# First attention: the maxima 12 steps ahead of the exponentials, and the first batch's rows on ScalarE's queue

## The chip, the cores and the metric

The kernel runs on one core of one Trainium2 chip. The metric is device time in microseconds of one execution. A core has TensorE (PE: matrix products and transpositions into PSUM), VectorE (DVE), ScalarE (ACT), GpSimd (POOL) and SyncE (SP); each engine works off its own list of instructions in order, and they meet at semaphores. DMAs are issued here by SP, and at one later place by ScalarE, each on a queue of its own; the transfers themselves run on 16 DMA engines.

## The reference, cut to what matters

Four blocks follow each other, each added to its input through a gate: a cross attention, a mixture of experts, an mLSTM attention, and a transformer block. The change lies in the first, which computes for 16 batches (of a query sequence of 256 and a key sequence of 256 positions, 16 heads of 8 features):

```python
q = _split_heads(jnp.einsum('bsf,of->bso', q_in, Wq) + bq)
k = _split_heads(jnp.einsum('bsf,of->bso', k_in, Wk) + bk)
v = _split_heads(jnp.einsum('bsf,of->bso', v_in, Wv) + bv)
scores = jnp.einsum('bhqd,bhkd->bhqk', q, k) * scale
attn = jax.nn.softmax(scores, axis=-1)
out = jnp.einsum('bhqk,bhkd->bhqd', attn, v)
...
x = x + jnp.tanh(g_xattn[0]) * _L0_xattn_ref(_layernorm(x, axis=-1), ctx_2048, ...)
```

The softmax is taken with its maxima subtracted.

## The kernel before, in words

`layer0_attention` (line 667) writes one list for each engine: `layer0_sp` (166), `layer0_pe` (262), `layer0_act` (382), `layer0_dve` (480), `layer0_pool` (628). All five walk through the same steps `t = 0 ... A_STEPS - 1`. A step is two heads, so a batch is `A_PAIRS = 8` steps and 16 batches are `A_LAST = 128`.

Each score product is made twice. The first time (`score_max`, line 291) serves the maxima alone: VectorE reduces each bank to negated maxima, `a_negmax` (line 547). The second time (`exponentials`, line 315) the stacked operand `a_qs` has three more rows, the negated maxima of the batch split into three bf16 parts, against rows of ones in `a_ks`; so the bank holds the scores less their maximum, and ScalarE takes the exponential (line 442). The second walk is `LEAD` steps behind the first: it works on step `n = t - LEAD`. `LEAD` is 8 + 6 = 14 before.

The maxima of batch b are complete at `t = 8 * (b + 1)` (`turned_at`). Then they go this way:

- TensorE transposes them into bank 7 (line 303), in the middle of the step.
- ScalarE copies the bank twice, as float32 and as bf16 (lines 434 and 435).
- GpSimd makes the second and third part (lines 642, 644, 646); then it splits two units of weights that are kept for a later stage (lines 650 and 652).
- SP issues three DMAs (`max_rows`, line 225) that lay the parts, 8 KB each, as rows into `a_qs`; the semaphore `max_in` tells of their landing.
- TensorE waits for `max_in` before the batch's first line 315, at `t = 8 * b + LEAD`.

In the steps where they are due, TensorE, ScalarE and VectorE also do: at even `n` the products with v (`times_v`, line 329), whose sums ScalarE copies (line 450); at odd `n` a transposition (line 339) and the division by the sums; at `n % 8 == 4` of each batch the output's transposition (line 348) with ScalarE's copy (line 471); one step later its projection (line 353), ScalarE's copy (line 477) and the addition to the residual (line 623). The output's transposition waits until the maxima of the batch two ahead have been copied, since both use bank 7.

SP's order is fixed as well. First come the loads, then for each of eight pairs of batches the stores of the q and k parts (line 181), and among them the first four stacks (lines 197 and 198: six DMAs of 192 KB that fill `a_qs` and `a_ks` for one batch). Only behind the last of these stores does SP begin its walk through the steps: at `t = 8 * (b + 1)` the rows of maxima of batch b (line 225), then the stores (line 212) of the kept weights split last, then loads (line 206) of the next ones into the same places, which wait for those stores to land; at `n % 8 == 7` the stack of the batch four ahead, once that place's products are done.

ScalarE takes the hyperbolic tangent of the gates at `n == -1` (line 465), with a load of its table.

The experts' stage begins with a transposition that waits for the last addition to the residual.

Of the kernel before, what the change touches and what calls it, by code (L numbers as in the profile page):

```python
# [24 lines left out]
DMA = 16  # L25
# [52 lines left out]
TERM_ROWS = len(QPART) * HD  # L78
MAX_ROWS = 3
# [3 lines left out]
A_PAIRS = HEADS // 2  # L83
# [1 line left out]
A_RING = 4  # L85
A_EXPS = 8
FIRST, ALL = 4, NB // 2
LEAD = A_PAIRS + 3 * A_PAIRS // 4
A_LAST = NB * A_PAIRS
A_STEPS = A_LAST + LEAD + 6  # L90
A_HALF = NB // 2
# [3 lines left out]
def pair_at(t, after):  # L95

    i, at = divmod(t - after, 2)
    return FIRST + i if at == 0 and 0 <= i < ALL - FIRST else None


def projection_bank(kind, i):

    return 2 + 3 * (i % 2) + "qkv".index(kind)


def turned_at(t):

    b, at = divmod(t - A_PAIRS, A_PAIRS)
    return b if at == 0 and 0 <= b < NB else None
# [56 lines left out]
def layer0_sp(k, m, s, ring):  # L166
# [17 lines left out]
    def stack(b):  # L184
        r, i = b % A_RING, b // 2
        flat = lambda t, first, count: t[first * HD:(first + count) * HD, :, :].rearrange("p h n -> p (h n)")
        parts_of = lambda n: units_of[n][b].rearrange("t (d h) n -> (t d) (h n)", d=HD)
        sp.wait_ge(ring["q_out"][i % A_SLOTS], 2 * len(STORED["q"]) * DMA * (i // A_SLOTS + 1))
        sp.wait_ge(ring["k_out"][i % A_SLOTS], 2 * len(STORED["k"]) * DMA * (i // A_SLOTS + 1))
        if b == 0:  # L190
            sp.wait_ge(s.ones, 1)
        elif b < A_RING:
            sp.wait_ge(s.ones_in, (A_RING - 1) * DMA)
        else:
            sp.wait_ge(s.exp_scores, (b - A_RING + 1) * HEADS)
        for t in range(3):
            sp.dma_start(flat(m.qs[r], 3 * t, 3), parts_of("q")).then_inc(ring["stack_in"][r], DMA)
            sp.dma_start(flat(m.ks[r], 3 * t, 3), parts_of("k")[t * HD:(t + 3) * HD, :]).then_inc(ring["stack_in"][r], DMA)
# [3 lines left out]
    def load_kept(u):  # L202
        r = u % KEPT_SLOTS
        if u >= KEPT_SLOTS:
            sp.wait_ge(ring["kept_out"][r], 2 * DMA * (u // KEPT_SLOTS))
        sp.dma_start(kept_places(k, u, units[u][0].shape)[0], units[u][0]).then_inc(ring["kept_in"][r], DMA)
# [7 lines left out]
    def kept(b):  # L214

        for u in kept_of(b - 1):
            store_kept(u)
        for u in kept_of(b + 1):
            load_kept(u)

    def max_rows(b):
        sp.wait_ge(s.max_split, b + 1)
        for part in range(MAX_ROWS):
            row = TERM_ROWS + part
            sp.dma_start(m.qs[b % A_RING][row:row + 1, :, :].rearrange("o h (q n) -> o (h q) n", q=2),
                         m.mparts[b % 2][:, part, :]).then_inc(ring["max_in"][b % A_RING], DMA)
# [17 lines left out]
    for t in range(A_STEPS):  # L244
        b = turned_at(t)
        if b is not None:
            max_rows(b)
            if b == 0:
                for u in range(KEPT_SLOTS):
                    load_kept(u)  # L250
            else:
                kept(b)
        n = t - LEAD
        if n >= 0 and n % A_PAIRS == A_PAIRS - 1 and n // A_PAIRS + A_RING < NB:
            stack(n // A_PAIRS + A_RING)
# [6 lines left out]
def layer0_pe(k, m, s, ring):  # L262
# [97 lines left out]
    for t in range(A_STEPS):  # L360
        n = t - LEAD
        for side in range(2):
# [19 lines left out]
def layer0_act(k, m, s, ring):  # L382
    act, banks = k.nc.scalar, k.banks

    def root(chunk):
        act.wait_ge(s.var, chunk + 1)
        act.activation(m.rstd[chunk][:, :], m.rstd[chunk][:, :], ACT.Sqrt).then_inc(s.root)

    def rounded(kind, i):
        n, r = "qk".index(kind), i % A_SLOTS  # L390
        bank = banks[projection_bank(kind, i)]
        act.wait_ge(s.qk_sums, 2 * i + n + 1)
        if i >= A_SLOTS:
            act.wait_ge(ring[f"{kind}_out"][r], 2 * len(STORED[kind]) * DMA * (i // A_SLOTS))
        act.activation(m.whole[r][:, n, :], bank[:, :], ACT.Identity, bias=m.bias[:, n:n + 1]).then_inc(s.qk_whole)
        act.activation(m.parts[r][:, n, 0, :], bank[:, :], ACT.Identity, bias=m.bias[:, n:n + 1]).then_inc(s.qk_rounded)

    def middle(kind, i):
        n, r = "qk".index(kind), i % A_SLOTS
        act.wait_ge(s.k_rest if n else s.q_rest, i + 1)  # L400
        act.copy(m.parts[r][:, n, 1, :], m.whole[r][:, n, :]).then_inc(s.k_middle if n else s.q_middle)

    def both_rounded(i):
        for kind in "qk":
            rounded(kind, i)
        if i % 2 and i // 2 + 1 < NCHUNK - 1:
            root(i // 2 + 1)
        if i == FIRST:
            root(NCHUNK - 1)

    def copy_v(i):
        act.wait_ge(s.v_sums, i + 1)
        act.wait_ge(s.v_copied, i)
        act.copy(m.vaug[:, 2 * i:2 * i + 2, :, :, 0:HD].rearrange("p b k h d -> p (b k) h d"),
                 banks[projection_bank("v", i)][:, :].rearrange("p (j h d) -> p j h d", j=4, h=HEADS)).then_inc(s.v_copied)

    def both_middles(i):
        for kind in "qk":
            middle(kind, i)
        if i >= FIRST:  # L420
            copy_v(i)

    root(0)
    act.wait_ge(s.weights_in, 5 * DMA)
    for i in range(FIRST):
        both_rounded(i)
        both_middles(i)

    def max_to_rows(b):
        i = b % 2  # L430
        act.wait_ge(s.max_turned, b + 1)
        if b >= 2:
            act.wait_ge(ring["max_in"][(b - 2) % A_RING], MAX_ROWS * DMA * ((b - 2) // A_RING + 1))
        act.copy(m.mrow[i][:, :], banks[7][0:32, 0:P])
        act.copy(m.mparts[i][:, 0, :], banks[7][0:32, 0:P]).then_inc(s.max_copied)

    def exponentials(b, h):
        at = b * HEADS + h
        act.wait_ge(s.exp_scores, at + 1)
        if at >= A_EXPS:  # L440
            act.wait_ge(s.weighted, (at - A_EXPS) // TILES + 1)
        act.activation(m.expo[at % A_EXPS][:, :, :].rearrange("p k q -> p (k q)"), banks[2 + h % 2][:, :], ACT.Exp,  # L442
                       scale=float(1 / np.sqrt(np.float32(P)))).then_inc(s.exped)

    def times_v(b, g):
        at = b * GROUPS + g
        act.wait_ge(s.weighted, at + 1)
        if at >= 2:
            act.wait_ge(s.turned_back, at - 1)
        act.copy(m.sumT[g % 2][:, :], banks[4 + g % 2][:, 0:POS]).then_inc(s.sums_copied)  # L450

    for t in range(A_STEPS):
        n = t - LEAD
        for side in range(2):
            if side and turned_at(t) is not None:
                max_to_rows(turned_at(t))
            if 0 <= n < A_LAST:
                exponentials(*divmod(2 * n + side, HEADS))
        if pair_at(t, 0) is not None:
            both_rounded(pair_at(t, 0))  # L460
        if pair_at(t, 1) is not None:
            both_middles(pair_at(t, 1))
        if n == -1:
            act.wait_ge(k.gates_in, DMA)
            act.activation(k.gates[:, :], k.gates[:, :], ACT.Tanh).then_inc(k.gates_ready)
        if n % 2 == 0 and 2 <= n < NB * A_PAIRS + 2:
            times_v(*divmod((n - 2) // 2, GROUPS))
        if n >= 12 and (n - 12) % A_PAIRS == 0:
            b = n // A_PAIRS - 1
            act.wait_ge(s.out_sums, b + 1)  # L470
            act.activation(m.outT[b % 2][:, :], banks[7][:, 0:POS], ACT.Identity, bias=m.bias[:, 2:3]).then_inc(s.out_turned)
        if n >= 13 and (n - 13) % A_PAIRS == 0:
            b = n // A_PAIRS - 1
            act.wait_ge(s.proj_sums, b + 1)
            if b >= 2:
                act.wait_ge(s.added, b - 1)
            act.activation(m.proj[b % 2][:, :], banks[7][:, 0:POS], ACT.Identity, bias=m.bias[:, 3:4]).then_inc(s.projected)


def layer0_dve(k, m, s, ring):  # L480
# [117 lines left out]
    for t in range(A_STEPS):  # L598
        n = t - LEAD
        for side in range(2):  # L600
# [66 lines left out]
def layer0_attention(k):  # L667
    with ExitStack() as stack:
        m, (s, ring) = layer0_memory(k, stack), layer0_semaphores(k)
        layer0_sp(k, m, s, ring)  # L670
        layer0_pe(k, m, s, ring)
        layer0_act(k, m, s, ring)
        layer0_dve(k, m, s, ring)
        layer0_pool(k, m, s, ring)
    return s, m.normed, ring["kept_out"]
# [2088 lines left out]
```

## Time and profile before

| | us |
|---|---|
| median of 3 runs (lowest to highest) | 1635.97 (1635.55 to 1641.28) |
| the profiled execution | 1636.16 |
| its span | 1634.8 |
| TensorE busy in the span | 1564.2 |
| first attention, from the first line 291 to the last line 623 | 31.3 to 302.6 |

Times in the profile are microseconds from the start of the span. A timeline row gives start, duration, engine, line, operation with output and inputs, and in brackets the idle time of the engine before it with what ended that. PE is busy with products, PEld with loading weights for them. PEclk is the granted clock of TensorE as a share of 2.4 GHz: 0.50 is 1.2 GHz. `SPq` and `ACTq` are DMA issues of SP and ScalarE. "To landing" is the time from the start of an issue until the transfer's semaphore is complete.

### The profile page before, as it was taken

How to read it: one execution, taken by the hardware profiler on the slowest of the kernel's cores; microseconds unless marked ns; L12 is line 12 of the kernel's file. 1: busy time of each engine (PE TensorE's matmuls, PEld its weight loads, DVE VectorE, ACT ScalarE, POOL GpSimd, SP SyncE). 2: the span in 40 equal slices, each digit the busy share in tenths (PEclk: the TensorE clock that was granted, in tenths of full speed). 3: DMA queues.
4: the chain of work that ended last, by engine and by line, in shares of the span. 5: the costliest groups of instructions: out<-in, count | busy, mean ns of one | idle time of the engine just before them, and what ended most of it. 6: DMA issues, size and time to landing. Idle time of an engine off the chain costs nothing.

```text
span 1634.8 us, 30450 instructions
## 1 busy us (share of the span) xinstructions
PE 1564.2 (96%) x10956; PEld 1252.0 (77%) x10956; DVE 1093.4 (67%) x2092; ACT 986.9 (60%) x2013; POOL 656.1 (40%) x582
## 2 busy tenths in 40 slices
PE   5699999799999999999999999899999999999999
PEld 3356665378888888888887456788888888888888
DVE  6778888478644446444445667988777877687665
ACT  4478888545433334433333767677787787787553
POOL 3333333133435333333333034676454457555100
PEclk8799999899999999999999999999999999999999
DMA  8867775254433434443430004344334444552320
GB/s 231 228 182 203 191 206 160 101 145 117 108 114 99 113 101 113 113 113 113 107 100 4 8 6 138 109 144 130 124 116 148 132 141 132 174 148 84 79 53 26
DMA packets 115783, 198.34 MB, mean 121 GB/s; under 512 B 17361, under 2 KB 64277, under 8 KB 112809
## 3 DMA queue, kind: packets, MB, share of 16 engines
q1 hardware_dynamic: 115538, 196.37, 41.7%
q8 instruction: 89, 1.46, 0.4%
q14 instruction: 60, 0.49, 0.1%
q10 hardware_dynamic: 96, 0.01, 0.0%
HBM read 167.64 MB, written 27.83 MB: 120 GB/s over the span
## 4 chain that ended last, share of the span: by engine, by line
PE 51%; issue 22%; POOL 13%; DVE 6%; ACT 4%; DMA 2%; SPq 1%; POOLq 0%; DVEq 0%; ACTq 0%
POOL e_hidden L1147 12%; PE bank L68 8%; PE bank L70 8%; PE bank L69 8%; PE bank L291 4%; PE bank L329 4%; PE bank L315 3%; PE bank L2195 3%; PE bank L2163 3%; PE bank L2185 1%; PE bank L1452 1%; PE bank L1451 1%; PE bank L1462 1%; ACT b_turned L2269 1%; PE bank L1471 1%
## 5 line engine op out<-in xcount | busy, mean ns | idle before, releaser
L1147 POOL TENSOR_TENSOR e_hidden<-e_gated,e_comb_wide 128x512 f32<-128x512 f32 x132 | 211.1, 1599 | 346.6 <-DVE e_gated L1112 326.8
L986 ACT CAST e_hidden_hi<-e_hidden 128x512 fp32r<-128x512 f32 x132 | 82.0, 621 | 318.2 <-POOL e_hidden L1147 318.2
L1103 DVE TENSOR_TENSOR e_hidden_lo<-e_hidden,e_hidden_hi 128x512 fp32r<-128x512 f32 x132 | 98.2, 744 | 212.8 <-ACT e_hidden_hi L986 212.8
L70 PE MATMUL bank<-e_x_hi,e_weights_lo 128*128 128x512 f32 x520 | 205.7, 396 | 0.0
L68 PE MATMUL bank<-e_x_hi,e_weights_hi 128*128 128x512 f32 x520 | 204.5, 393 | 0.7 <-ACT e_comb_rows L944 0.7
L69 PE MATMUL bank<-e_x_lo,e_weights_hi 128*128 128x512 f32 x520 | 204.4, 393 | 0.0
L2269 ACT ACTIVATE b_turned<-bank,b_swap_bias 64x512 f32<-64x512 f32 x256 | 174.9, 683 | 31.3 <-PE bank L70 27.0
L547 DVE TENSOR_REDUCE a_negmax<-bank 128x2 f32<-128x512 f32 x256 | 165.0, 684 | 38.6 <-PE bank L291 38.1
L442 ACT ACTIVATE a_exp<-bank 128x512 f32<-128x512 f32 x256 | 143.9, 596 | 25.5 <-PE bank L315 17.1
L2411 POOL TENSOR_TENSOR b_turned<-b_turned,b_rope_q 128x512 f32<-128x512 f32 x64 | 83.3, 1301 | 173.6 <-ACT b_turned L2269 173.6
L68 PE MATMUL bank<-e_weights_hi,e_hidden_hi 128*128 128x256 f32 (+1 forms) x528 | 147.8, 280 | 2.9 <-DVE e_hidden_lo L1103 2.9
L70 PE MATMUL bank<-e_weights_hi,e_hidden_lo 128*128 128x256 f32 (+1 forms) x528 | 149.0, 282 | 0.0
L69 PE MATMUL bank<-e_weights_lo,e_hidden_hi 128*128 128x256 f32 (+1 forms) x528 | 148.0, 280 | 0.0
L1112 DVE TENSOR_TENSOR e_gated<-e_silu,bank 128x512 f32<-128x512 f32 x132 | 90.6, 686 | 54.4 <-PE bank L70 41.9
L291 PE MATMUL bank<-a_ks,a_qs 72*128 72x256 bf16 x512 | 103.6, 287 | 11.7 <-DVE a_negmax L547 10.2
L70 PEld LDWEIGHTS bank<-e_x_hi,e_weights_lo 128*128 128x128 f32 x520 | 97.5, 188 | 21.6
L68 PEld LDWEIGHTS bank<-e_x_hi,e_weights_hi 128*128 128x128 f32 x520 | 98.1, 189 | 18.5 <-ACT e_comb_rows L944 1.0
L69 PEld LDWEIGHTS bank<-e_x_lo,e_weights_hi 128*128 128x128 f32 x520 | 97.6, 188 | 17.8
L2258 ACT ACTIVATE b_probs<-b_probs,b_peak 128x128 f32<-128x128 f32 x256 | 99.3, 392 | 16.1 <-DVE b_peak L2343 16.0
L68 PEld LDWEIGHTS bank<-e_weights_hi,e_hidden_hi 128*128 128x128 f32 (+1 forms) x528 | 99.1, 188 | 9.4 <-DVE e_hidden_lo L1103 3.7
L2359 DVE TENSOR_TENSOR b_straight<-b_straight,b_turned 128x512 f32<-128x512 f32 x128 | 105.3, 862 | 0.0
L68 PE MATMUL bank<-b_x_hi,b_qk_hi 128*128 128x512 f32 x256 | 101.5, 396 | 3.7 <-DVE b_straight L2327 3.6
(349 smaller groups left out, 4072.2 us busy)
## 6 DMA issues: line engine op xcount, KB each, us to landing
e_comb_wide<-e_combT SPq DMA_DIRECT2D x130, 256.0 KB, 4.1
e_raw<-in_e_weights SPq DMA_DIRECT2D x64, 384.0 KB, 4.6
b_qk_hi<-b_qk_parts SPq DMA_DIRECT2D x64, 256.0 KB, 2.7
b_qk_lo<-b_qk_parts SPq DMA_DIRECT2D x64, 256.0 KB, 3.1
a_qs<-a_q_parts SPq DMA_DIRECT2D x48, 192.0 KB
a_ks<-a_k_units SPq DMA_DIRECT2D x48, 192.0 KB
b_qk_parts<-columns SPq DMA_DIRECT2D x32, 256.0 KB, 2.7
b_vw_hi<-b_v_parts SPq DMA_DIRECT2D x16, 512.0 KB, 3.9
```

The lines of the kernel that those rows point to most:

```text
L68: pe.matmul(out, w_hi, x_hi, start=start, stop=False, skip_group_check=True)
L69: pe.matmul(out, w_hi, x_lo, start=False, stop=False, skip_group_check=True)
L70: return pe.matmul(out, w_lo, x_hi, start=False, stop=stop, skip_group_check=True)
L291: last = pe.matmul(bank[:, qb * POS:(qb + 1) * POS], m.qs[r][0:TERM_ROWS, h, qb * P:(qb + 1) * P], m.ks[r][0:TERM_ROWS, h, :], start=True, ...
L442: act.activation(m.expo[at % A_EXPS][:, :, :].rearrange("p k q -> p (k q)"), banks[2 + h % 2][:, :], ACT.Exp, scale=float(1 / np.sqrt(np.f ...
L547: dve.tensor_reduce(m.negmax[b % 2][:, h, :], banks[h % 2][:, :].rearrange("p (q n) -> p q n", q=2), AX.X, ALU.max, negate=True).then_inc( ...
L1103: dve.tensor_tensor(lo[rows, :], m.hidden[at % 2][rows, :], hi[rows, :].bitcast(F32), ALU.subtract).then_inc(s.hidden_lo)
L1112: dve.tensor_tensor(m.gated[i][rows, :], m.silu[i][rows, :], up[rows, :], ALU.mult).then_inc(s.gated)
L1147: pool.tensor_tensor(m.hidden[i][rows, :], m.gated[i][rows, :], m.comb_wide[u % E_RING][rows, chunk * BANK:(chunk + 1) * BANK], ALU.mult). ...
L2258: last = act.activation(w.probs[n % 3][:, b, :], w.probs[n % 3][:, b, :], ACT.Exp, bias=w.peak[i][:, b:b + 1], accum_out=w.total[i][:, b:b ...
L2269: last = act.activation(w.turned[i][dst:dst + half, which, :], banks[bank][src:src + half, :], ACT.Identity, bias=m.swap_bias[dst:dst + ha ...
L2359: dve.tensor_tensor(w.straight[n % 2][:, which, :], w.straight[n % 2][:, which, :], w.turned[n % 2][:, which, :], ALU.add).then_inc(s.rotated)
```

## The change

`LEAD` goes from 14 to 12, so line 315 follows line 291 of the same heads by 12 steps, and there are two steps less in all. And the rows of maxima of batch 0 are no longer issued by SP but by ScalarE, right behind its two copies, after a wait for GpSimd's split. SP's and TensorE's waits are otherwise the same.

```diff
-LEAD = A_PAIRS + 3 * A_PAIRS // 4
+LEAD = A_PAIRS + A_PAIRS // 2
...
         b = turned_at(t)
         if b is not None:
-            max_rows(b)
+            if b:
+                max_rows(b)
             if b == 0:
                 for u in range(KEPT_SLOTS):
                     load_kept(u)
...
         act.copy(m.mrow[i][:, :], banks[7][0:32, 0:P])
         act.copy(m.mparts[i][:, 0, :], banks[7][0:32, 0:P]).then_inc(s.max_copied)
+        if b == 0:
+            act.wait_ge(s.max_split, 1)
+            for part in range(MAX_ROWS):
+                row = TERM_ROWS + part
+                act.dma_start(m.qs[0][row:row + 1, :, :].rearrange("o h (q n) -> o (h q) n", q=2),
+                              m.mparts[0][:, part, :]).then_inc(ring["max_in"][0], DMA)
```

## Rows read from the trace of the kernel before

**Rows 1.** Page, part 1: TensorE, busy us (share of the span) x instructions.

```profile
PE 1564.2 (96%) x10956; PEld 1252.0 (77%) x10956; DVE 1093.4 (67%) x2092; ACT 986.9 (60%) x2013; POOL 656.1 (40%) x582
```

**Rows 2.** Busy times by stretch: PE, PEld, DVE, ACT, POOL, PEclk, DMA share, GB/s.

```profile
62.00:71.00 9.00, 6.66 (x24) 1.54 (x23) 8.42 (x15) 2.35 (x5) 2.26 (x4) 0.50 0.90 223
71.00:76.00 5.00, 0.37 (x3) 0.10 (x2) 0.90 (x2) 0.00 (x0) 0.00 (x0) 0.50 0.83 223
76.00:88.50 12.50, 12.50 (x73) 6.68 (x73) 6.62 (x11) 6.75 (x13) 8.44 (x11) 0.50 0.42 148
100.00:113.78 13.78, 13.78 (x143) 8.29 (x141) 11.77 (x26) 11.53 (x25) 4.75 (x8) 1.00 0.74 199
```

**Rows 3.** Chain of waits, 60 to 100 us: start, us, what.

```profile
67.36 3.31 SPq L181
...
73.03 2.83 DMA a_qs<-a_mparts
```

**Rows 4.** Timeline, 56 to 82 us: start, us, engine, line, operation [idle before].

```profile
63.43 1.28 ACT L465 ACT_TABLE_LOAD   x1
...
64.33 0.42 POOL L646 TENSOR_TENSOR a_mparts<-a_mrow,a_mparts 32x128 bf16<-32x128 f32 x1
...
67.88 1.21 PE L291 MATMUL bank<-a_ks,a_qs 72*128 72x256 bf16 x4 [0.19 <-DVE a_negmax L547]
...
75.90 0.61 PE L315 MATMUL bank<-a_qs,a_ks 75*128 75x256 bf16 x2 [4.63 <-DMA a_qs<-a_mparts]
```

**Rows 5.** Line 1332, the one place where ScalarE issues DMAs.

```profile
L1332 ACTq DMA_DIRECT2D context_log_first<-m_peak_parts x3: 592/611/691, 914.7 to 916.1; - x3
...
DMA to landing us min/median/max: 1.8/1.8/1.8
```

**Rows 6.** DMA issues from 64.1 to 65.1 us: KB each, median us to landing.

```profile
a_q_parts<-a_parts SPq DMA_DIRECT2D x2, 192.0 KB, 8.6
```

**Rows 7.** TensorE timeline, last batches, exponentials alone.

```profile
280.54 0.44 PE L348 MATMUL bank<-ident,a_outq 128*128 128x128 f32 x2
...
292.44 0.44 PE L348 MATMUL bank<-ident,a_outq 128*128 128x128 f32 x2
```

**Rows 8.** TensorE timeline, 109 to 128 us, batch 3 in mid-attention.

```profile
110.97 0.27 PE L303 MATMUL bank<-ident,a_negmax 128*32 128x128 f32 x1
...
117.71 0.38 PE L315 MATMUL bank<-a_qs,a_ks 75*128 75x256 bf16 x2
...
120.85 0.38 PE L315 MATMUL bank<-a_qs,a_ks 75*128 75x256 bf16 x2
```

**Rows 9.** Line 225, issues of batch 3; then landings of batches 7, 10, 13.

```profile
L225 SPq DMA_DIRECT2D a_qs<-a_mparts x3: 508/590/592, 113.1 to 114.3; - x3
...
DMA to landing us min/median/max: 3.3/3.3/3.5
...
DMA to landing us min/median/max: 6.4/6.6/6.8
...
DMA to landing us min/median/max: 4.1/4.3/4.4
```

**Rows 10.** Waits, 196 to 240 us: us in total, times, longest.

```profile
PEld bank L315 <- DMA a_qs<-a_mparts: 0.4, 1, 0.4
```

**Rows 11.** SP's timeline, 203 to 231 us.

```profile
203.04 1.57 SPq L206 DMA_DIRECT2D columns<-in_b_wv  x2
...
209.61 1.78 SPq L225 DMA_DIRECT2D a_qs<-a_mparts  x3
...
218.31 1.93 SPq L206 DMA_DIRECT2D columns<-in_b_wv  x2
...
230.96 1.66 SPq L206 DMA_DIRECT2D columns<-in_b_wo  x2
```

**Rows 12.** ScalarE timeline, a step with copies of maxima.

```profile
111.36 0.24 ACT L434 COPY a_mrow<-bank 32x128 f32<-32x128 f32 x1
...
112.51 0.37 ACT L450 COPY a_sumT<-bank 128x256 f32<-128x256 f32 x1 [0.26 <-PE bank L329]
```

## The prediction, made before the changed kernel was run

> **What bounds the kernel now.** I read the page first for the engine that is nearly full: TensorE is busy for 96% of the span [rows 1]. The change touches only the first attention, so I then read the busy times by stretch [rows 2]. From 100 us on one batch of eight steps takes 13.78 us, TensorE is busy in all of it at the full clock, and VectorE and ScalarE have some 2 us to spare: TensorE sets the pace there. From 71 to 76 us nothing computes: TensorE is busy for 0.37 us of 5. The chain of waits says why [rows 3]: SP's queue is at the last stores of the q and k parts, whose last issue alone holds it for 3.31 us; behind them come the three rows of maxima of batch 0, and the last of these lands 2.83 us after its issue. Only then the first score product with the maxima (line 315) starts, at 75.90, after a wait of 4.63 us [rows 4]. Those rows had been ready at 64.33 + 0.42 = 64.75 us [rows 4]: they lay 6 us in front of a queue.
>
> What follows hangs on this point without a gap: the next stage begins when the last batch's residual is added, so a microsecond won or lost in the attention is one of the whole span.
>
> **The change part by part.**
>
> *Batch 0's rows on ScalarE's queue.* ScalarE now waits, after its two copies, for the split (until 64.75 instead of 63.4) and then issues three DMAs. An issue on its queue took 0.61 us at the median elsewhere in this kernel, and the transfer 1.8 us with little else under way [rows 5]. So the third is issued at about 64.8 + 1.2 = 66.0. When it lands is the unknown. From below it is 1.8 us (67.8); from above 8.6 us, the landing of the stores that SP issued at the same moment [rows 6] (74.6). I take the 2.83 us that the same three rows needed on SP's queue among the same stores [rows 3], since those rows overtook stores issued just before them: 68.8. Behind the waiting ScalarE lie the tanh of the gates with its table load (1.28 us) [rows 4] and the first exponential; the issues end at 66.6, so table load and tanh end near 68.2, and the first exponential wants its bank at 69.4. That cover is 1.2 us; without it each further microsecond is lost in full. On SP's queue the three issues go, and the four first loads of kept weights move up by 3 us; VectorE's and TensorE's work there waits for none of them, so this costs nothing.
>
> *Lead of 12 steps.* TensorE now reaches the first line-315 product in step 12. Before, step 12 began at 67.88 [rows 4], with one score product ahead of it (0.4 us at the half clock): ready at 68.3. With rows at 68.8, line 315 starts at about 68.9 instead of 75.90: **7.0 us earlier** (7.6 at best, 1.2 if the rows take 8.6 us). But it starts at step 12 and not 14, so two more steps hold maxima and exponentials, and two fewer hold exponentials alone. The former cost 13.78 / 8 = 1.72 us each [rows 2]; the latter (292.44 - 280.54) / 8 = 1.49 [rows 7]. That is 2 x 0.23 = **0.5 us back**. The half clock costs the same in both kernels: from 76 to 88.5 the granted clock was 0.50 [rows 2] and is taken to rise as long after the start as before.
>
> *The maxima's way to the exponentials, per batch.* Its steps are the transposition (line 303), ScalarE's two copies, GpSimd's three, SP's three issues and the landing. In batch 3 line 303 runs at 110.97 and the batch's first line 315 at 120.85 [rows 8]: 9.88 us. Now this product takes the place of the one two steps sooner, at 117.71 [rows 8] (the output's transposition and projection move with the exponentials and stay inside): **6.74 us are left**. The way itself: SP's first issue is at 113.1, 2.15 us after line 303, the third at 114.3, 1.2 us later [rows 9]; so a landing of up to 6.74 - 3.35 = 3.4 us is hidden. Before it was 6.5, which the trace confirms: only batch 10 took longer (6.8) [rows 9], and it is the only one of the steady batches that waited, 0.4 us [rows 10]. Landings of batches 3 to 6 and 14, 15 are below the new limit and cost nothing. They pass it from batch 7 (3.5), peak in batch 10 (6.8) and are back to 4.4 in batch 13 [rows 9]. At the peak that is 6.8 - 3.4 = 3.4 us late.
>
> Does this add up over the seven batches? The rows land late because the next batch's stacked q and k lie ahead of them, and SP issues those only behind the loads of kept weights, which wait for stores that lie behind the rows before. Batch 10's rows were issued from 209.61 on, the third at 210.8, and landed at 210.8 + 6.8 = 217.6; the loads began at 203.04 before them, at 218.31 behind them and next at 230.96 [rows 9, 11]. That loop runs by itself, at 15.3 and 12.7 us a turn, whether TensorE waits or not. So TensorE falls back to the loop's schedule once, and a wait in batch 8 shortens those in 9 and 10: together the largest lateness, **3.4 us lost**. The lower bound is 2.4, as stacks of the early batches, which waited for exponentials, may now go up to 1 us sooner.
>
> *ScalarE's copies of the maxima* now fall into the step of the output's transposition. They hold ScalarE for some 0.3 us (two of 0.24 us, overlapped, from 111.36) and ScalarE is idle 0.26 us ahead of the sums' copy in the same step [rows 12]. Their old step gets the same time back. I take zero; were it not covered, 0.3 us x 15 batches = 4.5 us, and a gain of that size where they were is the other end. Bank 7 is free in time: the output's transposition follows the maxima's by a whole group of line 329.
>
> *Sum*: -7.0 + 0.5 + 3.4 = -3.1 us. The profiled execution took 1636.16 us (span 1634.8), so 1633.1; the median of the runs shown is 0.2 lower, so **1633 us**.
>
> **The rivals.**
>
> *The late rows add up (A, slower).* If the loads follow the rows' issue, and not their landing, each batch has the lateness of its own row: a triangle over batches 7 to 13 with the peak 3.4, some 3.4 x 7 / 2 = 11.8 us. Then -7.0 + 0.5 + 11.8 = +5.3: 1641.5. It decides as soon as waits total more than 6.5 us. For it: the stores that the loads wait for are themselves issued right behind the rows, so they cannot land before TensorE's maxima allow it. Against: around batch 10 they came 0.7 us after the landing [rows 9, 11].
>
> *Batch 0's rows stay behind the stores (B).* The change then does not do what it says. The third lands 8.6 us after its issue at 66.0, line 315 starts near 74.7, the gain shrinks to 1.2: -1.2 + 0.5 + 3.4 = +2.7, 1639. For it: the DMA engines were 0.90 busy from 62 to 71 us [rows 2]. Against: SP's rows were issued behind stores and landed 2.83 us later [rows 3]. The Trainium skill, "DMA: Bandwidth & Descriptors", section "Issuing engines are not separate DMA queues", says that DMAs of all issuing engines run on the same 16 engines and interleave, and that another queue saves issue time only. By that rule this rival would be likelier than I make it; here the issue time is itself the 6 us in question, so the rule leaves most of the gain.
>
> *The clock (C).* The half clock after the start lasted 12.6 us for five steps (75.90 to 88.5) that at full clock would take 5 x 1.72 = 8.6. The new start has no pause of 4.6 us ahead of it. If the higher level is granted at once, 4 us more are won: 1629. For it: the pause goes. Against: it was 0.50 from 62 us on, long before the pause [rows 2]. A second such stretch, after a wait in mid-attention, would cost the same 4 us.
>
> **How the numbers follow.** My forecast gets 0.52, A 0.22, B 0.13, C 0.13. The predicted time is that of the first. About 0.5% (8.2 us, so below 1627.8 or above 1644.2) is what a measurement of this kernel can tell from no change. To come out faster, C must meet rows that are hardly late: 0.06. To come out slower, A must meet B, or uncovered copies: 0.07. Same: 0.87. The range runs from C with little lateness, 1628, to just above A, 1642; beyond lie the combinations.
>
> **What would show it.** Right: the first line 315 starts near 69 us; line 225 counts 45 issues on SP and three stand on ScalarE's queue; TensorE waits for the rows of maxima in about three batches between 8 and 10, some 3.4 us in all; line 303 stays 13.78 us apart elsewhere; the last sums come about 3 us earlier. Wrong: waits for rows in six or seven batches and more than 6 us (A); a first start past 72 us (B); the clock row of the first 12 us above 0.5 (C). A steady batch longer than 13.78 us without a wait for rows would mean that ScalarE's copies were not covered.

## The result and the profile after: slower by 0.5%

| | before | after |
|---|---|---|
| median, us | 1636.2 (1635.55 to 1641.28, 6 runs) | 1646.14 (1643.83 to 1648.71, 6 runs) |
| ratio | 1 | 1.0054 (95% interval 1.0041 to 1.0068) |
| profiled execution / its span, us | 1636.16 / 1634.8 | 1648.1 / 1646.5 |
| line 303 (304 after) of batch 0, 2, 15, us | 62.59, 97.18, 276.24 | 63.88, 97.15, 289.82 |
| last residual addition starts, us | 302.08 | 313.11 |

The forecast was 1633 with a range of 1628 to 1642: the median lies above that range, and the kernel became slower where a small gain was forecast. From line 304 on, TensorE's lines carry a number one higher in the new kernel; ScalarE's, VectorE's and GpSimd's lines behind the new issue go up by seven.

The page's first part of the new kernel, beside [rows 1], shows TensorE with 4 us more of work and a span 12 us longer: most of the loss is waiting.

```profile
PE 1567.9 (95%) x10956; PEld 1257.2 (76%) x10956; DVE 1097.6 (67%) x2092; ACT 987.7 (60%) x2013; POOL 657.0 (40%) x582
```

The busy times by stretch (columns as in [rows 2]; 113.46 to 127.61 is one whole batch):

```profile
62.00:71.00 9.00, 5.07 (x17) 1.15 (x17) 7.94 (x14) 3.52 (x7) 2.26 (x4) 0.53 0.92 234
71.00:76.00 5.00, 1.49 (x8) 1.06 (x9) 0.42 (x1) 0.60 (x1) 0.00 (x0) 0.50 0.90 246
76.00:88.50 12.50, 12.50 (x101) 7.16 (x99) 8.85 (x17) 8.59 (x17) 7.19 (x10) 0.72 0.19 68
...
113.46:127.61 14.15, 13.87 (x144) 8.41 (x142) 12.14 (x26) 11.59 (x25) 4.82 (x8) 1.00 0.75 201
185.00:190.00 5.00, 4.72 (x46) 3.02 (x44) 4.78 (x9) 4.14 (x9) 3.76 (x5) 1.00 0.85 132
190.00:195.00 5.00, 0.65 (x4) 0.43 (x4) 1.12 (x4) 0.29 (x1) 0.00 (x0) 0.73 0.69 213
195.00:200.00 5.00, 5.00 (x36) 2.49 (x35) 2.19 (x4) 2.71 (x5) 0.00 (x0) 0.59 0.64 182
200.00:205.00 5.00, 5.00 (x57) 2.68 (x57) 4.24 (x9) 3.98 (x11) 0.62 (x2) 1.00 0.78 164
```

The pause from 71 to 76 us is still there. A batch takes 14.15 us and TensorE is idle for 0.28 of it, where it was never idle in 13.78 before. And from 190 to 195 TensorE almost stands still, after which it works at half clock (0.59 from 195 to 200) before it is back at 1.00.

**The start.** The chain of waits of the new kernel (start, us, what), beside [rows 3]:

```profile
65.61 0.42 POOL a_mparts L653
66.06 0.66 ACTq L441
66.75 0.61 ACTq L441
67.39 7.08 DMA a_qs<-a_mparts
74.51 0.61 PE bank L316 x2
```

The rows are issued 5.6 us sooner and land only 1.4 us sooner. In this execution all that precedes batch 0's line 304 happened 1.29 us later (line 303 or its counterpart starts at 61.4 to 64.2 us in the traces of all kernels here, whatever their edits), so the start counted from that line came 2.7 us sooner (10.63 us behind it, not 13.31).

**The steady batches.** VectorE's groups from 100 to 180 us (line, shapes, count, busy us and mean ns; the addition took 485 ns before), and the timeline around one addition:

```profile
L630 DVE SCALAR_TENSOR_TENSOR resid<-a_proj,gates,resid 128x256 f32<-128x256 f32 x6 | 5.6, 941 | 1.0 <-ACT a_proj L484 1.0
```

```profile
142.37 1.27 POOL L659 TENSOR_TENSOR columns<-columns 128x512 fp32r<-128x512 f32 x1
...
143.54 0.94 DVE L630 SCALAR_TENSOR_TENSOR resid<-a_proj,gates,resid 128x256 f32<-128x256 f32 x1 [0.16 <-ACT a_proj L484]
...
143.59 0.61 POOL L657 CAST columns<-columns 128x512 fp32r<-128x512 f32 x1
...
144.40 2.47 DVE L554 TENSOR_REDUCE a_negmax<-bank 128x2 f32<-128x512 f32 x4
...
145.13 0.39 PE L292 MATMUL bank<-a_ks,a_qs 72*128 72x256 bf16 x2 [0.28 <-DVE a_negmax L554]
```

The residual addition moved with the exponentials, two steps sooner against line 304, and there GpSimd is still splitting kept weights. The addition starts 0.10 us before the subtraction of line 659 ends, GpSimd's next conversion runs at its usual 0.61 us, and the addition takes 0.94 us. VectorE goes on with four reductions without a gap, 0.46 us later than it would have, and TensorE waits for the first. In the kernel before, the addition came 1.3 us behind the end of the splitting:

```profile
143.19 1.27 POOL L652 TENSOR_TENSOR columns<-columns 128x512 fp32r<-128x512 f32 x1
...
145.76 0.48 DVE L623 SCALAR_TENSOR_TENSOR resid<-a_proj,gates,resid 128x256 f32<-128x256 f32 x1 [0.16 <-ACT a_proj L477]
```

**The late rows.** The waits for rows of maxima up to 320 us (in total, times, longest), then line 225's issues of batch 8, and SP's timeline around them:

```profile
PE bank L316 <- DMA a_qs<-a_mparts: 11.4, 5, 4.7
```

```profile
L225 SPq DMA_DIRECT2D a_qs<-a_mparts x3: 514/591/1023, 185.1 to 186.7; - x3
...
DMA to landing us min/median/max: 6.4/7.6/7.7
```

```profile
176.71 1.55 SPq L206 DMA_DIRECT2D columns<-in_b_wv  x2
178.38 0.32 SPq L197 DMA_DIRECT2D a_qs<-a_q_parts  x1
...
180.60 0.36 SPq L198 DMA_DIRECT2D a_ks<-a_k_units  x1
185.08 2.21 SPq L225 DMA_DIRECT2D a_qs<-a_mparts  x3
187.34 2.05 SPq L212 DMA_DIRECT2D b_qk_parts<-columns  x4
195.09 1.57 SPq L206 DMA_DIRECT2D columns<-in_b_wv  x2
```

Without the start's 4.74 us, TensorE waited 6.67 us: 0.79, 4.35, 0.47 and 1.06 in batches 7, 8, 10 and 13. In batch 8 the rows lie behind the loads of kept weights and the six stacked transfers, and take 7.7 us. Line 304 then came 20.52 us after the one before: 14.15, the wait of 4.35, and 2.0 for the half clock behind it.

**The sum in the trace**, from the table: start and half clock up to batch 2's line 304, 33.27 us instead of 34.59: -1.3. From there to batch 15's line 304, 192.67 instead of 179.06: +13.6, of which 13 x 0.37 = 4.8 is the longer batch and 8.8 the late rows with their clock. From there to the last addition, 23.29 instead of 25.84: -2.55, the two steps that now lie earlier. Together +9.7, and +11.0 with the chance offset of 1.29. This is the account of one execution, 2 us slower than the median of the six; how late the rows were in the others is not known.

### The profile page after: what moved, and what is told of

It is laid out like the page before. It is cut to its first block, busy times and chain, and to the rows that moved or that the text cites. A ratio compares the mean times of both kernels' runs of the same rounds, so it can differ in the third digit from the quotient of the medians.

```text
span 1646.5 us, 30450 instructions
## 1 busy us (share of the span) xinstructions
PE 1567.9 (95%) x10956; PEld 1257.2 (76%) x10956; DVE 1097.6 (67%) x2092; ACT 987.7 (60%) x2013; POOL 657.0 (40%) x582
## 4 chain that ended last, share of the span: by engine, by line
PE 49%; issue 21%; POOL 13%; DVE 8%; ACT 4%; DMA 3%; SPq 1%; POOLq 0%; ACTq 0%; DVEq 0%
POOL e_hidden L1154 12%; PE bank L68 8%; PE bank L69 8%; PE bank L70 8%; PE bank L292 3%; PE bank L2202 3%; PE bank L2170 3%; PE bank L330 3%; PE bank L316 3%; DMA a_qs<-a_mparts 2%; PE bank L2192 1%; PE bank L1459 1%; PE bank L1458 1%; PE bank L1469 1%; ACT b_turned L2276 1%
## 5 line engine op out<-in xcount | busy, mean ns | idle before, releaser
L316 PE MATMUL bank<-a_qs,a_ks 75*128 75x256 bf16 x512 | 99.9, 279 | 12.1 <-DMA a_qs<-a_mparts 11.4
```

Source lines behind the costliest of these rows:

```text
L316: last = pe.matmul(bank[:, kb * POS:(kb + 1) * POS], m.ks[r][0:ROWS, h, kb * P:(kb + 1) * P], m.qs[r][0:ROWS, h, :], start=True, stop=True)
```

## The experiments

Ratios are to the kernel before on the same chip, with 95% intervals; times inside traces are counted from batch 0's line 303 where its chance offset matters.

**One part alone: the lead.** `LEAD = A_PAIRS + A_PAIRS // 2`, all rows on SP's queue.

> Only the lead of 12 steps; batch 0's rows of maxima stay on SP's queue. Theory: the start of line 315 stays near 75.9 us as before (SP's queue releases the rows), and the steady cost of the changed kernel stays whole: batches 14.15 us apart instead of 13.78, the residual's addition on VectorE 0.94 us instead of 0.48, waits for rows in the later batches of 5 to 8 us. So some 13 us slower than before, 1.5 to 4 us slower than the changed kernel: 1647 to 1650. Rival (ScalarE's queue is what hurts, by its waits or by slower landings): the lead alone is near the time before, 1636 to 1638.

Measured: 1642.57 us, 1.0043 (1.0029 to 1.0057): slower as expected, less than expected. The addition took 0.94 or 0.95 us and the batch 14.15, or more with a wait for rows, in all steady batches but two; in those two it took 0.48 us and the distances of line 303 were 13.85 and 13.77. The meeting had begun there as in the others, with 0.11 us of GpSimd's subtraction left, but the addition went ahead of the conversion, which took 0.89 us:

```profile
114.95 1.27 POOL L652 TENSOR_TENSOR columns<-columns 128x512 fp32r<-128x512 f32 x1
...
116.11 0.48 DVE L623 SCALAR_TENSOR_TENSOR resid<-a_proj,gates,resid 128x256 f32<-128x256 f32 x1 [0.16 <-ACT a_proj L477]
...
116.17 0.89 POOL L650 CAST columns<-columns 128x512 fp32r<-128x512 f32 x1
```

TensorE's waits for late rows were short in this execution (the longest 0.58 and 0.82 us, where 5 to 8 in all had been expected), and the first line 315 waited 8.33 us, as the rows landed no sooner than before. The harm is in the lead.

**The other part alone: ScalarE's queue.** Lead 14, batch 0's rows as in the change.

> Only batch 0's rows on ScalarE's queue; the lead stays 14. Theory: the rows land some 7 us after their issue, near 73 to 74.5 us, and line 315 starts 1.5 to 3 us earlier than before; batches stay 13.78 us apart. 1633.5 to 1634.5. Rival (ScalarE's queue hurts): slower than before. If the 7 us were chance, the start is at TensorE's readiness, near 71.3, and the time 1631.5.

Measured: 1638.72 us, 1.0006 (0.9992 to 1.0019): no difference, where 1633.5 to 1634.5 had been expected. Its trace has line 316 start 10.28 us behind line 304 instead of 13.31 and no later wait, and that execution was 2.8 us shorter than the profiled one before; but the 12 runs lie between 1631.51 and 1641.46. The rows' landing was the same as in the changed kernel (line 441, issue and landing):

```profile
L441 ACTq DMA_DIRECT2D a_qs<-a_mparts x3: 600/608/612, 66.0 to 67.3; - x3
...
DMA to landing us min/median/max: 6.9/6.9/7.2
```

**The addition out of the splitting's way.** The changed kernel, and:

```diff
+        if b >= 2:
+            pool.wait_ge(s.added, b - 1)
         for u in kept_of(b):
```

> The changed kernel, but GpSimd begins the splitting of the kept weights of batch b only when VectorE has added the residual of batch b - 2. Theory one (VectorE's addition with two inputs from SBUF stretches while GpSimd reads SBUF): the addition takes 0.48 us again, batches are 13.78 us apart where no row is late, 13 x 0.37 = 4.8 us are won against the changed kernel: 1640 to 1642. Theory two (ScalarE's copies of the maxima in the step of the output's transposition make the batch longer): the addition may get shorter, but batches stay 14.15 us apart and the time stays 1644 to 1647. Late rows remain in both.

Measured: 1642.97 us, 1.0043 (1.0029 to 1.0057). The addition is back at 0.48 us and the steady batch at 13.78, with ScalarE's copies where the change has them: theory one holds and theory two falls. But only 1.1 thousandths (1.8 us) of the 4.8 show in the time, and its interval overlaps that of the changed kernel. In the one trace of each, more came through: from batch 2's line 304 to batch 15's it took 189.23 us and not 192.67, 3.4 less. The rest went to the clock. The waits for rows were 0.23, 0.89, 4.74 and 0.25 us behind the start's, 6.1 in all as against 6.7, but after the longest of them TensorE worked at half clock for 8.5 us, which cost 4.1 us (that batch took 22.64 = 13.78 + 4.74 + 4.1) and not 2.0:

```profile
186.50:191.50 5.00, 0.35 (x3) 0.07 (x2) 1.43 (x4) 0.52 (x2) 1.85 (x3) 0.92 0.73 213
191.50:200.00 8.50, 8.41 (x52) 4.31 (x56) 3.85 (x7) 3.96 (x7) 0.00 (x0) 0.50 0.64 161
```

Whether a faster TensorE meets later rows, so that the two costs depend on each other, is not shown by this. One pair of traces points that way: with the lead alone the attention started 14.2 us behind line 303, and not 10.6, and later waited 1.4 us for rows, and not 6.7.

**The rows out of the stack's way too.** The edit before, and SP also issues the stacked q and k of a later batch ahead of the next loads of kept weights (which wait for stores), not behind them:

```diff
         for u in kept_of(b - 1):
             store_kept(u)
+        if b + A_RING > NB:
+            load_next(b)
+    def load_next(b):
         for u in kept_of(b + 1):
             load_kept(u)
...
             stack(n // A_PAIRS + A_RING)
+            load_next(n // A_PAIRS + 1)
```

> As the run with the later splitting, and SP issues the stacked q and k of a batch ahead of the next loads of kept weights instead of behind them (for batches 1 to 12). Theory: rows of maxima are late because those stacks go late, behind loads that wait for stores; now the stack goes some 5 us after line 303 and has drained before the next rows, which land within 3.4 us in every batch. No wait for rows but that of batch 0, and no half clock in mid-attention: 5 to 8 us won against the run with the later splitting, 1633 to 1636. Rival (rows are late because the DMA engines are full at that time, whatever the order): waits for rows in batches 7 to 13 stay, 3 us or more in all, and the time stays above 1639.

Measured: 1635.83 us, 0.9993 (0.9983 to 1.0003), as expected. Rows land 2.3 us after their issue at the median, the transpositions of the maxima are 13.78 or 13.79 us apart from batch 2 to batch 12, and only the last batches wait (0.15, 1.34 and 1.21 us). From 1.0043 to 0.9993 is 8.2 us: the price of the late rows with their clock.

**The stack alone**, with the splitting where the change has it.

> The changed kernel with SP issuing the stacked q and k of a later batch ahead of the next loads of kept weights; GpSimd's splitting stays where the changed kernel has it, under the residual addition. The run with both edits gave 0.9993 of the kernel before and the one with the splitting alone moved 1.0043. Theory one (two costs that stand apart: late rows with the half clock behind them, about 8 us, and the slow addition, 0.37 us in each of 13 batches): no waits for rows of maxima over 1 us before batch 11, period 14.15, addition 0.94, and 4 to 5 us more than the run with both edits: ratio near 1.002. Rival (the slow addition only takes time in which the rows would have been late anyway): ratio 0.999 to 1.000, as with both edits.

Measured: 1636.09 us, 0.9997 (0.9983 to 1.001). The ratio is the rival's, but this run did not test the rival. The loads, now behind the stack, land later, so GpSimd's splitting starts later and no longer meets the addition in the same way:

```profile
141.98 0.48 DVE L635 SCALAR_TENSOR_TENSOR resid<-a_proj,gates,resid 128x256 f32<-128x256 f32 x1 [0.16 <-ACT a_proj L489]
...
142.06 0.87 POOL L662 CAST columns<-columns 128x512 fp32r<-128x512 f32 x1 [1.87 <-DMA columns<-in_b_wqk]
```

Here the addition starts 0.08 us first and takes 0.48 us; GpSimd's conversion takes 0.87 instead of 0.61. In the other steady batches of this trace the addition took 0.48 to 0.57 us. One edit in the order of SP's queue takes back the whole loss.

**The meeting made on purpose, first try.** The kernel before, its splitting held until the projection of an earlier batch, `pool.wait_ge(s.proj_sums, b - 1)`.

> The kernel before (lead 14, rows of batch 0 on SP), with one wait added: GpSimd starts the splitting of the kept weights of a batch only when ScalarE has copied the projected output of the batch before, that is, at the moment at which VectorE starts that batch's residual addition. Theory one (the addition is slow because GpSimd's splitting runs under it, and the slow addition holds up the next reduction of scores): line 623 takes about 0.94 us instead of 0.48 in the steady batches, the batch's period goes from 13.78 to about 14.15 us, and 13 batches cost about 4.8 us: ratio near 1.003. Rival (the period of the kernel after comes from ScalarE's copies of the maxima, which share a step with the output's transposition, and the slow addition is hidden): the addition is slow, but the period stays 13.78 and the time that of the kernel before within 1 us.

Measured: 1636.22 us, 0.9999 (0.9987 to 1.0011). It says nothing on either theory, since the meeting failed to come about: the conversion ran from 143.63 to 144.24, the addition from 144.11 in 0.48 us, and it was GpSimd's next subtraction that took 1.41 us instead of 1.27. With 0.13 us of a conversion left, the addition was not held up.

**Second try**, 1.1 us sooner: `pool.wait_ge(s.out_turned, b - 1)`.

> The kernel before (lead 14, rows of batch 0 on SP), with GpSimd's splitting of the kept weights held until ScalarE has copied the turned output of an earlier batch, 1.1 us sooner than in the first run of this kind, where the residual addition came first and ran in 0.48 us. Now the addition should start inside GpSimd's subtraction (1.27 us) and not beside its conversion. Theory one (an addition that starts inside GpSimd's splitting waits for it, and the next reduction of scores and TensorE wait with it): line 623 takes 0.9 us or more, the period goes from 13.78 to 14.15 us or more, 13 batches cost at least 4.8 us: ratio 1.003 or above. Rival (the longer period of the changed kernel comes from ScalarE's copies, the slow addition is covered): line 623 is slow, the period stays 13.78, the ratio 1.000.

Measured: 1640.29 us, 1.0012 (1.0000 to 1.0024). The addition starts inside the subtraction and takes 0.73 us:

```profile
145.42 1.26 POOL L654 TENSOR_TENSOR columns<-columns 128x512 fp32r<-128x512 f32 x1
...
146.24 0.73 DVE L623 SCALAR_TENSOR_TENSOR resid<-a_proj,gates,resid 128x256 f32<-128x256 f32 x1 [0.16 <-ACT a_proj L477]
146.64 0.80 POOL L652 CAST columns<-columns 128x512 fp32r<-128x512 f32 x1
```

0.25 us more in the addition gave a batch of 13.94 or 13.95 us, 0.16 more, with lead 14 and no change on ScalarE. So the slow addition is not covered and the rival falls. The size stayed below what was expected, as the addition was held up half as long as in the changed kernel: 13 x 0.16 = 2.1 us. The ratio's 2.0 agrees, but its interval reaches from 0 to 3.9 us, and in this trace a wait for rows of 1.58 us came on top; it is the batch that shows the cost, not the time.

**Batch 0's rows ahead of the last stores.** Lead 14, and in SP's order:

```diff
+            if b == A_RING - 1:
+                max_rows(0)
             stack(b)
...
-            max_rows(b)
+            if b:
+                max_rows(b)
```

> The kernel before (lead 14) with the rows of maxima of batch 0 still on SP's queue, but issued ahead of the stacked q and k of batch 3 and of the last pair's stores. Theory one (rows issued early land late only because of what was issued ahead of them): the rows are issued at about 65 to 67 us, land in some 3 us, and the first line 315 starts in its own step at about 71 us without a wait, 4.6 us sooner than before: about 1632.5, ratio 0.997. Rival (all transfers of that stretch share engines that are full, so that a small transfer issued at 65 to 67 us lands near 74 whatever its queue and its place): the first line 315 starts near 74, a gain of 2 us: ratio 0.999.

Measured: 1634.7 us, 0.9983 (0.9972 to 0.9995). The rows were issued at 66.0 to 67.3, the same moment as on ScalarE's queue, and landed 1.9 us later:

```profile
L225 SPq DMA_DIRECT2D a_qs<-a_mparts x3: 586/591/596, 66.0 to 67.3; - x3
...
DMA to landing us min/median/max: 1.9/1.9/1.9
```

The first line with rows starts in its own step, 8.47 us behind batch 0's line 306, without a wait. Theory one holds and the rival falls. The rows did not overtake anything: SP issued nothing from 61.4 to 66.0, as it waited for GpSimd's split, the stores before had landed, and the DMA engines were 0.05 busy (columns as in [rows 2]):

```profile
66.00:68.00 2.00, 1.40 (x6) 0.39 (x6) 1.89 (x4) 0.14 (x1) 0.00 (x0) 0.50 0.05 8
```

The expected ratio, 0.997, was not quite reached, as the next wait took part of the gain back: 1.45 us for batch 1's rows at 88.88.

**Everything, at lead 12**: the splitting behind the addition, the stack first, and batch 0's rows ahead of the last stores.

> Lead 12, with GpSimd's splitting behind the residual addition, the stacked q and k ahead of the next loads of kept weights, and the rows of batch 0 on SP's queue ahead of batch 3's stacked q and k and the last stores (nothing of them on ScalarE's queue). Against the run with the first three edits and the rows on ScalarE's queue (0.9993), only the start changes. Theory one (the place ahead of the stores lets the rows land in some 3 us): the first line 315 starts near 70 us instead of 74.8, and the ratio is about 0.996 to 0.997. Rival (the engines are full, the place does not matter): the first start stays at 74 to 75 and the ratio at 0.999 to 1.000.

Measured: 1635.31 us, 0.9994 (0.9981 to 1.0008). Line 323 starts at 67.60 without a wait, 5 us sooner against line 311 than with the rows on ScalarE's queue, yet the ratio is the rival's: TensorE waits 1.65 us for batch 1's rows at 86.99, falls to half clock (0.50 from 88 to 90 us) and waits 1.14 again at 103.34. Both theories had only asked about the first start. What is next late comes from GpSimd's queue: in this kernel and in the one before it GpSimd splits batch 0's kept weights ahead of batch 1's maxima.

**GpSimd's order turned**: batch 1's maxima are split ahead of batch 0's kept weights. First lead 14 with batch 0's rows ahead of the stores, then lead 12 with everything.

```diff
+    def split_kept(b):
         for u in kept_of(b):
...
     for b in range(NB):
         split_maxima(b)
+        if b == 1:
+            split_kept(0)
+        if b:
+            split_kept(b)
```

> Lead 14, rows of batch 0 on SP ahead of the last stores (0.9983 by itself), and GpSimd splits the maxima of batch 1 ahead of the kept weights of batch 0 instead of behind them. In the run without that, the rows of batch 1 were issued only at 85.77 us and TensorE waited 1.45 us for them, with the half clock for some 4 us behind it. Theory (GpSimd's order holds batch 1's rows): batch 1's rows are issued some 3 us sooner, the wait and the second stretch at half clock go, 1.45 + 2 = 3 to 4 us more: ratio 0.996 to 0.9965. Rival (the rows of batch 1 lie behind the loads of kept weights, 3.85 us of issue on SP's queue, or land late for another reason): the wait stays and the ratio is 0.998 as before.

> Lead 12 with the splitting behind the residual addition, the stacked q and k ahead of the loads, rows of batch 0 on SP ahead of the last stores (0.9994 together), and GpSimd's splitting of batch 1's maxima ahead of the kept weights of batch 0. Without the last, TensorE waited 1.65 us for batch 1's rows at 86.99 and 1.14 us at 103.34, with the half clock from 87 to 91 us. Theory: both early waits go, and 1.65 + 2 + about 1 us with them: ratio 0.996 to 0.9975. Rival (lead 12 leaves too little for the rows whatever the order on GpSimd): a wait of the same size for batch 1 or 2 stays, ratio 0.999 to 1.000.

Measured: 1631.4 us, 0.9968 (0.9956 to 0.9981) at lead 14, and 1632.32 us, 0.9974 (0.9964 to 0.9983) at lead 12. The first is just above the expected 0.996 to 0.9965, the second inside its range. The wait for batch 1's rows is gone in both, and at lead 14 these rows are issued at 77.95 instead of 85.77. The stretches at lead 14:

```profile
71.00:76.00 5.00, 4.96 (x24) 3.53 (x25) 4.09 (x7) 2.86 (x5) 0.00 (x0) 0.50 0.96 217
76.00:88.50 12.50, 12.50 (x122) 6.37 (x121) 9.12 (x19) 9.09 (x19) 8.48 (x11) 0.89 0.78 257
```

Both beat the kernel before and the changed one. Lead 12, with all its edits, shows no advantage over 14 once the rows of batch 0 and 1 are early; it still waits 1.06 and 0.81 us for rows late in the attention.

## Why the prediction missed

**What bounds the kernel** held: the attention hands every microsecond on, and the last addition 11.0 us later made the profiled execution 11.9 us longer.

**"I take the 2.83 us that the same three rows needed on SP's queue."** This failed. The rows took 7.1 us, near the upper bound of 8.6, and rival B came true: a start at 74.51, forecast there as 74.7. The reason given for 2.83, that the rows overtook stores issued just before them, was a misreading. In the trace of the kernel before, the last store before the rows was issued at 67.36 and took 7.9 us, to 75.3; the rows were issued from 70.7 on, took 4.1, 2.8 and 2.8 us, and landed from 74.8 to 75.9. So they were issued last and landed last, but for 0.5 us, and 2.83 us did not show rows passing stores. On ScalarE's queue the rows were issued among the stores and landed among them, at 73.3 to 74.5 us, the stores at 73.2 to 76.5. That the same three transfers, issued at the same 66 us, take 1.9 us ahead of the stores and 7.1 among them on another queue shows that what else is under way decides. The Trainium skill, "DMA: Bandwidth & Descriptors", section "Issuing engines are not separate DMA queues", says that another queue saves issue time only; the trace agrees: 5.6 us of issue time were saved and 1.4 us of landing. The start's term, -7.0 + 0.5, measured -1.3 - 2.55 = -3.9 from batch 0's line 304 on; part of that is the half clock, which ended some 8.5 us after the start and not 12.6 (rival C in part). That TensorE would be ready for line 315 at 68.3, 5.7 us behind line 303, held: with the rows early and lead 12 the line started 5.69 us behind, without a wait.

**"ScalarE's copies ... I take zero."** ScalarE's wait ahead of the sums' copy stayed at 0.26 us, so that step held. But nothing in the sum looked at VectorE: the change moves the residual addition too, and the prediction followed only the output's transposition and projection ("move with the exponentials and stay inside"). The step that failed is that "inside" meant no cost. The addition went from 0.48 to 0.94 us and the batch from 13.78 to 14.15, 4.8 us in all. The prediction's own sign for this, a longer batch without a wait for rows, did appear, and its reading there ("ScalarE's copies were not covered") was wrong: with the addition moved out of the splitting the batch was 13.78 again, with ScalarE's copies unchanged. The Trainium skill, "SBUF — State Buffer", section "Who interferes with whom", states that a VectorE instruction with two inputs in SBUF contends with a GpSimd instruction that reads SBUF, and that the one that starts second blocks. The traces agree: 0.48 to 0.94 or 0.73 us where GpSimd was first, and a GpSimd conversion of 0.61 to 0.87 where the addition was. With only some 0.1 us of GpSimd's instruction left, though, the recorded starts do not tell who goes next.

**"3.4 us lost"** to late rows. The mechanism was right and the size off. The 6.74 us left from line 303 to the line with the rows came out as 7.0 (6.6 where the batch is back at 13.78), and waits were confined to few batches; but one of them alone was 4.35 us, and the four came to 6.67, about rival A's threshold of 6.5. The half clock after the wait, named under rival C with 4 us, added some 2.0. The term was +8.8. The step that failed is that the landing times were taken over from the kernel before: batch 8's last row, 4.2 us there, took 7.7 here. The argument that the loads "run by themselves" does not hold for the batch that stopped: the next loads came at 195.09, 18.4 us after those at 176.71, and not 12.7 to 15.3. Moving the stack ahead of them removed the waits up to batch 11, which shows that the order on SP's queue makes them; why the landing grew in batch 8 and not in batch 10 stays open.

**The sum**: -3.9 + 4.8 + 8.8 = +9.7 where -6.5 + 0 + 3.4 = -3.1 was forecast, so the late rows were 5.4 us off, the addition 4.8 and the start 2.6. No rival had it, since each changed one term, and three were off together, all to the slow side. A combined case of A and B stood among the slower ones with 0.07.

## What to carry to other kernels

When work is moved by some steps, list every instruction that moves with it, on every engine, and ask beside which work of the other engines it now runs: a vector instruction of 0.48 us cost 0.37 us per batch only because it met another engine's. The short transfers here were late because of what else was under way, so a new place in the order helped and another queue hardly did; and look for the next late thing before counting the gain (here GpSimd's order, 1.5 thousandths by the ratios beside 1.7 for the rows' place, with overlapping intervals). An edit's effect on the time is not the price of one term: removing the addition's cost alone gave back some 1.8 of 4.8 us (a difference that the intervals do not separate from none), while a new order on SP's queue gave back all of the loss, because it removed late rows and moved GpSimd's splitting as well.

## What was not expected of the hardware

- The price of a meeting between the addition and GpSimd's splitting follows from what is left of GpSimd's instruction when the addition starts: 0.28 us left gave 0.56, 0.35 gave 0.63, 0.46 gave 0.74 and 0.66 gave 0.94, that is 0.48 plus all but 0.20 of it, in the traces of four kernels. With 0.13 us or less left it is 0.48, unless GpSimd's next instruction goes first and the addition waits for that one: with 0.10 or 0.11 us left this happened in all 13 meetings of the changed kernel and in 11 of 13 with the lead alone. What decides there is not known.
- A stop in mid-attention costs more than itself: after waits of 4.35 and 4.74 us the granted clock was 0.5 to 0.6 for 5 to 8.5 us. Not every stop did this: after the 1.58 us of the second try with GpSimd held back it stayed at 1.00. From the first product with the rows it took 12.6 us to rise in the kernel before, 8.5 in the changed one and about 7 in the fastest; what sets this was not tried.
- Batch 0's rows on ScalarE's queue alone start the attention 3 us sooner in the trace and do not move the median of 12 runs (1.0006). The trace is of one of the fastest of them, 1633.5 us; what the slower ones did is left open.
